# Attention streams with another order of steps, and masks added as four 64x64 tiles

**Profile.** The page is one execution under the profiler, slowest core; times in us unless marked ns, Lnnn a source line. Parts: engine busy times, 40 slices in busy tenths (PEclk is TensorE's granted clock), DMA queues, the critical chain, the costliest instruction groups (busy, mean ns, idle before and its releaser), DMA issues. The chain is left out here.

```text
span 1379.9 us, 24102 instructions
## 1 busy us (share of the span) xinstructions
PE 1045.7 (76%) x8519; PEld 633.9 (46%) x8577; DVE 788.9 (57%) x1948; ACT 681.9 (49%) x1427; POOL 395.2 (29%) x498
## 2 busy tenths in 40 slices
PE   3369999998478999639999993337668878993774
PEld 2237777776234444216666662113334434551343
DVE  5646666663266666385666663244455556665575
ACT  1236666666125554537778772315444445552221
POOL 0177777774332210051211224211112222301000
PEclk9989999999679999858999996658887788997877
DMA  4400000000132120130000001243241322210001
GB/s 134 79 0 3 1 0 0 0 1 1 29 51 39 29 44 3 32 91 1 0 0 0 0 1 14 32 60 44 29 55 26 56 36 43 41 16 1 0 0 30
DMA packets 52290, 35.28 MB, mean 26 GB/s; under 512 B 12599, under 2 KB 49644, under 8 KB 52076
## 3 DMA queue, kind: packets, MB, share of 16 engines
q1 hardware_dynamic: 52204, 34.14, 14.7%
HBM read 11.51 MB, written 1.05 MB: 9 GB/s over the span
## 5 line engine op out<-in xcount | busy, mean ns | idle before, releaser
L1205 DVE TENSOR_REDUCE self_peak<-self_scores 128x4 f32<-128x1024 f32 (+1 forms) x96 | 117.1, 1223 | 92.7 <-PE self_scores L1321 91.9
L1114 ACT ACTIVATE self_probs<-self_scores 128x1024 f32<-128x1024 f32 x96 | 98.2, 1023 | 133.1 <-PE self_scores L1352 132.4
L1711 DVE TENSOR_TENSOR moe_h_low<-moe_h,moe_h_high 128x512 fp32r<-128x512 f32 x128 | 88.2, 689 | 75.3 <-ACT moe_h_high L1699 74.8
L570 ACT ACTIVATE seg_probs<-seg_scores,seg_neg_peak 128x80 f32<-128x80 f32 x256 | 80.5, 327 | 81.4 <-DVE seg_neg_peak L631 81.4
L522 POOL TENSOR_TENSOR seg_swapped<-seg_swapped,table 128x256 f32<-128x256 f32 x128 | 100.1, 782 | 63.5 <-DVE seg_swapped L628 63.5
L1205 DVE TENSOR_REDUCE cross_peak<-cross_scores 128x4 f32<-128x1024 f32 x64 | 78.1, 1224 | 52.2 <-PE cross_scores L1317 52.2
L1696 ACT ACTIVATE moe_h<-moe_h,b 128x512 f32<-128x512 f32 x128 | 84.7, 662 | 37.9 <-PE moe_h L1743 32.7
L676 PE MATMUL seg_proj<-seg_xs,seg_w_qkv 128*128 128x256 f32 x256 | 89.0, 434 | 6.5 <-ACT seg_xs L554 5.0
L1114 ACT ACTIVATE cross_probs<-cross_scores 128x1024 f32<-128x1024 f32 x64 | 65.3, 1023 | 57.7 <-PE cross_scores L1349 57.7
L1310 PE MATMUL self_scores<-stack 48*128 48x256 bf16 (+1 forms) x512 | 43.0, 272 | 53.4 <-DVE self_peak L1205 52.0
L1699 ACT ACTIVATE moe_h_high<-moe_h 128x512 fp32r<-128x512 f32 x128 | 76.7, 599 | 4.0
(11 more groups left out here) (396 smaller groups left out, 2493.2 us busy)
## 6 DMA issues: line engine op xcount, KB each, us to landing
stack<-cross_part SPq DMA_DIRECT2D x96, 64.0 KB
self_raw<-self_part SPq DMA_DIRECT2D x96, 64.0 KB
stack<-self_part SPq DMA_DIRECT2D x96, 64.0 KB
moe_raw<-in_L_ffn_W SPq DMA_DIRECT2D x16, 256.0 KB, 3.1
seg_w_qkv<-in_L_attn_W_qkv SPq DMA_DIRECT2D x1, 1536.0 KB
self_v_raw<-self_vT SPq DMA_DIRECT2D x16, 64.0 KB
out<-x SPq DMA_DIRECT2D x1, 1024.0 KB
self_y_raw<-self_oT_own SPq DMA_DIRECT2D x32, 24.0 KB
```

Source lines behind the costliest of these rows:

```text
L570: ins = act.activation(probs[:, r, i, :], scores[n % 2][:, A_KEYS * i:A_KEYS * i + A_KEYS], ACT.Exp, bias=neg_peak[:, r, i:i + 1], accum_o ...
L1114: act.activation(probs[:, u % RING, :], pairs[pair_of["exp", g, n]][:], ACT.Exp, scale=w["scale"])\
L1205: dve.reduce_max(to, heads, AX.X).then_inc(max_free, 1)
L1711: dve.tensor_tensor(h_part[1][:, s % RING, :], h_ps[s % RING][:], h_part[0][:, s % RING, :], ALU.subtract).then_inc(h_low, 1)
```

**Timings so far.**

| what | before |
|---|---|
| median of 3 runs (lowest, highest) | 1374.84 us (1372.89, 1376.32) |
| the profiled execution's own time | 1381.65 us |
| its span | 1379.9 us |
| mean granted clock of TensorE | 0.876 |
| PE busy | 1045.7 us (76%), 8519 matmuls |
| DVE busy | 788.9 us (57%) |
| ACT busy | 681.9 us (49%) |
| POOL busy | 395.2 us (29%) |

**Task.**

```python
scores = jnp.einsum('bhqd,bhkd->bhqk', q, k) * scale
scores = jnp.where(mask, scores, hidden)          # key mask, or causal
p = jax.nn.softmax(scores, axis=-1)
x = jnp.einsum('bhqk,bhkd->bhqd', p, v)
```

**Change tried.** Masks: the preparation makes a copy of each mask with its two halves of 64 partitions exchanged. A mask of a unit was two matmuls (one for each of two PSUM banks) with the 128 x 128 identity; now it is four with a 64 x 64 identity, one for each quarter of the array: rows 0 to 63 serve the first bank, rows 64 to 127 the second, and each writes 64 of the 128 output partitions.

Order: side tasks stand in other slots, and the self stream's opening list sends the parts of batches 0 and 1 off before the normalisation of the later batches and before the values.

```diff
+    c0["mask_q_swapped"] = keep("mask_q_swapped", [128, 2, 512], BF16)
+    c0["mask_k_swapped"] = keep("mask_k_swapped", [128, 512], BF16)
...
+                for w, names in ((c0, ("mask_q", "mask_k")), (c1, ("tri_q", "tri_k")), (own, ("tri_q", "tri_k"))):
+                    for k in names:
+                        for at in (0, 64):
+                            ins = dve.tensor_copy(w[k + "_swapped"][at:at + 64], w[k][64 - at:128 - at])
...
     if causal:
-        fill[0] += [("mid", 3), ("stack", 3), ("v", 1), ("v_rows", 1)]
-        fill[1] += [("norm1", -1), ("y_back", -1)]
-        fill[2] += [("parts", 1), ("oT", -1), ("y_out", -1), ("ln", 4)]
-        fill[3] += [("rows", 1), ("xT", 4), ("reorder", 3)]
-        fill[4] += [("norm0", 0), ("proj", 4)]
-        fill[5] += [("y", -1), ("hi", 4), ("v_order", 2)]
+        fill[0] += [("hi", 3), ("v", 1), ("v_rows", 1)]
+        fill[1] += [("norm1", -1), ("y_back", -1), ("mid", 3), ("stack", 3)]
+        fill[2] += [("reorder", 2), ("parts", 1), ("oT", -1), ("ln", 4)]
+        fill[3] += [("rows", 1), ("y_out", -1)]
+        fill[4] += [("norm0", 0), ("xT", 4), ("v_order", 2)]
+        fill[5] += [("y", -1), ("proj", 4)]
     else:
         fill[0] += [("mid", 3), ("stack", 3), ("v", 1)]
         fill[1] += [("norm1", -1)]
-        fill[2] += [("oT", -1)]
-        fill[3] += [("parts", 1), ("y", -1), ("ln", 4)]
+        fill[2] += [("oT", -1), ("ln", 4)]
+        fill[3] += [("parts", 1), ("y", -1)]
...
-        first = [("ln", 0), ("xT", 0), ("proj", 0), ("hi", 0), ("mid", 0), ("stack", 0)]
-        for g in range(1, BATCHES):
-            first += [("ln", g), ("xT", g)]
-            if g == 2:
-                first += [("proj", 1), ("hi", 1)]
-        first += [("v_all", n) for n in range(4)] + [("v_spread", 0), ("mid", 1), ("stack", 1)]
+        first = [("ln", 0), ("ln", 1), ("xT", 0), ("proj", 0), ("ln", 2), ("xT", 1), ("hi", 0), ("mid", 0), ("stack", 0),
+                 ("proj", 1), ("ln", 3), ("xT", 2), ("hi", 1), ("mid", 1), ("stack", 1)]
+        for g in range(3, BATCHES):
+            first += ([("ln", g + 1)] if g + 1 < BATCHES else []) + [("xT", g)]
+        first += [("v_all", n) for n in range(4)] + [("v_spread", 0)]
...
+                def quarter(out, name, cut, w, c, a):
+
+                    at = 64 * a
+                    src = w[name] if c == at else w[name + "_swapped"]
+                    return mm(out[c:c + 64], ident_b[at:at + 64, at:at + 64], src[(slice(at, at + 64),) + cut], start=False, stop=True)
...
-                        for a in range(2):
+                        for c, a in ((0, 0), (0, 1), (64, 0), (64, 1)):
                             if kh is None:
-                                ins = mm(heads[:, a, :], ident_b[:], w["mask_k"][:], start=False, stop=True)
+                                out, name, cut = heads[:, a, :], "mask_k", (slice(None),)
...
+                            ins = quarter(out, name, cut, w, c, a)
                         ins.then_inc(exp_full, 1)
```

More of the change, by code:

```diff
@@ L120, in prepare @@
     own["tri_q"], own["tri_k"] = tri("own_tri_q"), tri("own_tri_k")
+    c0["mask_q_swapped"] = keep("mask_q_swapped", [128, 2, 512], BF16)
+    c0["mask_k_swapped"] = keep("mask_k_swapped", [128, 512], BF16)
+    c1["tri_q_swapped"], c1["tri_k_swapped"] = tri("tri_q_swapped"), tri("tri_k_swapped")
+    own["tri_q_swapped"], own["tri_k_swapped"] = tri("own_tri_q_swapped"), tri("own_tri_k_swapped")
     chip["seg_mask_b"] = seg_mask_b = keep("seg_mask_b", [128, 4, A_KEYS], BF16)
@@ L365, in _ @@
                 dve.wait_ge(sines, 2)
-                dve.tensor_scalar(c1["sin"][:], c1["sin"][:], chip["rot_sign"], None, ALU.mult).then_inc(dve_done, 1)
+                link(dve.tensor_scalar(c1["sin"][:], c1["sin"][:], chip["rot_sign"], None, ALU.mult))
+                for w, names in ((c0, ("mask_q", "mask_k")), (c1, ("tri_q", "tri_k")), (own, ("tri_q", "tri_k"))):
+                    for k in names:
+                        for at in (0, 64):
+                            ins = dve.tensor_copy(w[k + "_swapped"][at:at + 64], w[k][64 - at:128 - at])
+                ins.then_inc(dve_done, 1)
                 dve.wait_ge(dve_done, 1)
@@ L1314, in do @@
                         heads = banks("max", g, n)
-                        for a in range(2):
+                        for c, a in ((0, 0), (0, 1), (64, 0), (64, 1)):
                             if qh is None:
-                                ins = mm(heads[:, a, :].rearrange("p (q k) -> p q k", q=2), ident_b[:], w["mask_q"][:, :, 0:SEQ],
-                                         start=False, stop=True)
+                                out, name, cut = heads[:, a, :].rearrange("p (q k) -> p q k", q=2), "mask_q", (slice(None), slice(0, SEQ))
                             else:
                                 keys = 128 if qh == 0 else SEQ
-                                ins = mm(heads[:, a, :].rearrange("p (x k) -> p x k", k=keys)[:, :, keys - 128:keys], ident_b[:],
-                                         w["tri_q"][:, 0:nh // 2, :], start=False, stop=True)
+                                out, name, cut = (heads[:, a, :].rearrange("p (x k) -> p x k", k=keys)[:, :, keys - 128:keys], "tri_q",
+                                                  (slice(0, nh // 2), slice(None)))
+                            ins = quarter(out, name, cut, w, c, a)
                         ins.then_inc(max_full, 1)
@@ L1346, in do @@
                         heads = banks("exp", g, n)
-                        for a in range(2):
+                        for c, a in ((0, 0), (0, 1), (64, 0), (64, 1)):
                             if kh is None:
-                                ins = mm(heads[:, a, :], ident_b[:], w["mask_k"][:], start=False, stop=True)
+                                out, name, cut = heads[:, a, :], "mask_k", (slice(None),)
                             else:
                                 wide = 128 if kh == 1 else SEQ
-                                ins = mm(heads[:, a, :].rearrange("p (x q) -> p x q", q=wide)[:, :, 0:128], ident_b[:],
-                                         w["tri_k"][:, 0:nh // 2, :], start=False, stop=True)
+                                out, name, cut = (heads[:, a, :].rearrange("p (x q) -> p x q", q=wide)[:, :, 0:128], "tri_k",
+                                                  (slice(0, nh // 2), slice(None)))
+                            ins = quarter(out, name, cut, w, c, a)
                         ins.then_inc(exp_full, 1)
```

**After the run.** Faster: a run takes 3.6% less time than it did.

| what | before | after |
|---|---|---|
| median of 4 runs each (lowest, highest) | 1375.58 us (1372.89, 1382.77) | 1326.08 us (1321.67, 1332.51) |
| ratio, with its 95% interval | | 0.9636 (0.9581 to 0.9691) |
| the profiled execution's span | 1379.9 us | 1323.0 us |
| mean granted clock of TensorE | 0.876 | 0.880 |
| PE busy | 1045.7 us | 1007.3 us, 9217 matmuls |

The kernel is 49.5 us faster by the medians and 56.9 us by the two profiled spans: the profiled execution of before was 6 us slower than its median, that of after 1 us faster. So stages are read to a few microseconds.

A forecast was written before the change was run, and what follows sets the result against it. TensorE was taken to bound cross0 and, in part, the self stream, where waits also counted. Gains of 22 + 15 + 20 + 18 + 5 - 3 = 77 us gave 1297 us, range 1270 to 1328.

The forecast's parts named there:

- the two largest terms of the order: Self stream: 20 us from sending the second batch's parts before the values, 18 us from moving the reordering copy later.
- The opening: Self stream's start: batch 1's parts leave before the values, removing VectorE's 27.43 us wait; 20 us counted as values land later.
- The copies moved five slots later: Self stream's steady part: the reordering copy's 28.0 us wait for its transfers goes; 18 us of gain are left.
- the 1 us a step that was subtracted: Self stream's steady part: TensorE waits for VectorE's later copy, right before the maxima needing it, over 1 us a step.
- The peak rows: Self stream's steady part: their 10.6 us of waiting gives back 5 us when sent ahead of the output's transfers.
- The masks: Four 64x64 tiles run side by side, halving streaming time: 22 us in cross0, 15 us in self stream (self and cross1).
- The forecast's 74 us of mask time: cross0: the two mask forms hold 40.3 and 33.8 us of TensorE; some 25 us to save, 22 counted.
- VectorE's maxima as the next limit: cross0: once masks are shorter, VectorE's maxima bind next, so 22 us is counted instead of some 25 us.
- The preparation: End of the preparation: the swapped mask copies add about 3 us of VectorE work.

**Why the prediction was near, and which terms were not.**

The forecast was 1297 us, from 77 us of gain, with a range up to 1328; the kernel came to 1326.08 us, 49.5 us faster. The direction was right, and the time lies 2 us inside the edge of the range. The main cause of the gain is the new order of steps: with the order alone and the old masks the kernel was 39.7 us faster than before (ratio 0.9712), and with the masks alone 4.8 us (ratio 0.9959). The term that failed is the masks; the two largest terms of the order came out at their size partly by luck.

**The opening (forecast 20 us for sending batch 1's parts ahead of the values) came out at 18.7 us, but only about half of it by that step.** VectorE's wait of 27.43 us for the transfers of batch 1 went, and the later values cost TensorE a wait of 16.50 us. From the first maximum to the first exponential that left 8.5 us. The other 10.2 us came ahead of the first maximum, where the new list starts the statistics of the next batch before it normalises this one: VectorE's waits for GpSimd there fell from 23.1 to 9.2 us. The forecast had no term for this. With the old opening put back into the changed kernel the two halves were 10.3 and 9.4 us longer; no run separates them.

**The copies moved five slots later (forecast 18 us left of 28.0) gave about their size, but not by that sum.** VectorE's 28.0 us of waiting for the transfers fell to nothing, and TensorE's new wait for the copies was 9.4 us, about the 1 us a step that was subtracted. But other waits came in their place: for the output's transfers 13.2 us, for the peak rows more than before. With the order alone the self steps were 19.6 us shorter, and only 6.8 us of that was idle time of TensorE. The other 12.9 us was busy time: the same matmuls ran faster, as the granted clock rose from 0.80 to 0.92. That fewer long waits brought the clock up is the likely reading, not shown by a run. The forecast had no term for the clock.

**The peak rows (forecast 5 us given back, for sending them ahead of the output's transfers) went the other way.** The step considered only the output's transfers ahead of the peak rows in the one queue. It overlooked the 12 transfers of the parts, which moved a slot later and now end right before them: in one step of the changed kernel these left from 960.66 to 969.64 us, and the peak rows, ready on ScalarE at 968.45, left at 969.68. TensorE's wait for the peak rows rose from 10.6 to 24.5 us over the whole kernel. It was 17.8 us with the order alone and 16.3 us with the masks alone, so both halves of the change add to it. With the parts sent a slot earlier in the changed kernel the wait was 8.0 us, yet the kernel was no faster (ratio 0.9629 against 0.9636): ScalarE then made the parts ahead of the first exponential, and TensorE waited 27.2 us for exponentials instead of 2.5 us. Waiting for the output's transfers, 13.2 us against 0.8 us before, was a price that the forecast left out; with the parts sent earlier it was 4.9 us, so it too came largely from the queue.

**The masks (forecast 22 us in cross0 and 15 us in the self stream, 37 in all) are the term that was mis-sized.** By the stages they gave 13.0 us alone and 19.6 us on top of the order, before the price of the preparation. That the tiles run side by side was right. Four 64x64 tiles start within 0.02 us, and the two masks of a unit take TensorE 0.55 us instead of 0.97, some 27 us in cross0. (The forecast's 74 us of mask time was read from rows of which one holds 106 of its 128 matmuls; all of them would make some 81 us, an estimate by that row's share.) But shortening TensorE's work by some 27 us shortened cross0 by only 6.8 us when done alone and by 11.6 us on top of the order (223.9 to 212.3 us). In the self steps and cross1 the masks gave 6.2 us alone and 8.0 us on top of the order. What took up the rest:

- The three pairs of PSUM banks. The units take the pairs in turn, so the scores for a unit's maxima can't start before the exponential three fills earlier has freed their pair; as TensorE became faster it waited there. In cross0 its waits for ScalarE's exponentials grew from 3.0 to 7.1 us, and those for a pair that VectorE frees behind a projection from 1.3 to 3.0 us, the same with the masks alone and in the changed kernel. With exponentials over half of the columns the waits for ScalarE fell to 3.3 us and cross0 was 7.1 us shorter. The forecast named VectorE's maxima as the next limit; maxima over half of the columns gave 5.0 us, over half of which lies behind the first exponential. Three profiles with cross0 alike differ by 1.7 us, so the order of the two is less certain than that both count. The Trainium skill, page "TensorEngine Tiling (Array Packing)", section "PSUM Bottleneck", says that tiling speeds up TensorE but not the emptying of PSUM, which may become the limit; this trace agrees in part, by those 7.1 us.
- The clock. TensorE was granted 1.00 of its clock, 2.4 GHz, from the first to the last exponential of cross0 before, and 0.93 with the masks alone. There it fell to 1.2 GHz at two waits for ScalarE (1.57 and 0.68 us) early in the stage, and behind three pauses of 1.83 us for normalised rows; before, the wait for ScalarE was 1.36 us, the pauses were 1.36 to 1.63 us, and no fall followed. 138.7 us busy at 0.93 would be 129 us at 1.00, so the lower clock cost at most some 10 us there (an estimate; part of the busy time doesn't scale). In the changed kernel, where the statistics come a slot earlier, the pauses for normalised rows were under 1 us; only the fall at the waits for ScalarE (1.57 and 0.63 us) was left, and the clock was 0.98. In the self steps it was 0.92 with the order alone and 0.85 with the masks on top. The Trainium skill, page "TensorE: Matmul & The Clock Gate", section "A second HAM failure mode: psum-queue depth-cycling", tells of a kernel that cycles through PSUM banks and whose short idles between groups of matmuls make the clock swing between its two levels; the fall at the waits for ScalarE, which are waits for banks, agrees, while the other three in cross0 came behind waits for VectorE's normalised rows.
- In the old order of the self stream, waits for transfers: TensorE's largest wait there, behind the copies, was 23.1 us in sum before and 26.2 us with the masks alone, so it came sooner to the same wait.

By these figures the clock was the larger part of cross0's shortfall with the masks alone (some 10 us against 5.8 us more of waiting for banks). In the changed kernel it was the smaller one: 133.3 us busy at 0.98 would be some 3 us less. This division is an estimate: no run held the clock while it changed the waits.

**The preparation (forecast 3 us for the swapped copies) was a little low.** Its stage went from 46.8 to 50.1 us in the two profiles compared, but all six kernels with the copies lie at 50.1 to 52.0 us and the two without at 46.6 and 46.8: 3.3 to 5.4 us.

**What to carry to other kernels.**

When an engine is near full and its work is cut, count the gain only up to the next release that it waits for: here some 27 us of TensorE's time brought 7 to 12. Look at the busy time and the granted clock of a stage beside its waits: here a new order took 19.6 us off a stage, and two thirds of that was the same matmuls at a higher clock. A task list that engines follow strictly in order is worth reading for transfers first: what stands in one queue ahead of the transfer that a step needs next, and whether the copy that uses it comes slots later. After such a move look for the wait that it makes, since the same step may now stand ahead of something more urgent on another engine.

**What the runs showed of the hardware.**

- Four bf16 matmuls of 64x64 tiles and 512 columns, on different rows and columns, started within 0.02 us and took 0.38 to 0.40 us each at full clock; two full-array ones took 0.59 to 0.61 us together.
- TensorE's granted clock differed between kernels whose busy share was nearly alike: in the steps of cross0 147.12 of 162.30 us at 1.00 before, 138.70 of 156.10 us at 0.93 with the masks alone. With the masks alone it fell once at two waits close together, of 1.57 and 0.68 us, and three times behind pauses of 1.83 us; before, single pauses of 1.36 to 1.63 us were followed by no fall.
- The clock rose with a new order alone: in the self steps the same matmuls took 142.44 us of busy time at 0.80 before and 129.59 us at 0.92 with the order alone.
- The 12 transfers of a batch's parts kept the queue for 8.98 us, 16 transfers of the values for 11.39 us; the two transfers of the peak rows, ready while the 12 were still leaving, left only behind them.
